# Vision transformer tower: probabilities times values in runs of 16 passes, another order of scores and maxima, and one wait fewer on VectorE

**Trace summary.** How to read it: one execution, slowest core, us unless ns; L and a number is a source line. 1 busy time by engine, 2 the same in 40 slices (tenths; PEclk the granted TensorE clock), 3 DMA queues, 4 the chain that set the end, 5 groups by cost and what they waited for, 6 DMA issues and landing times.

```text
span 4433.7 us, 118621 instructions
## 1 busy us (share of the span) xinstructions
PE 4136.1 (93%) x37256; PEld 2885.0 (65%) x37256; DVE 2843.0 (64%) x8798; ACT 2590.6 (58%) x6081; POOL 2115.8 (48%) x2759
## 2 busy tenths in 40 slices
PE   6999999999999999999999999999999999999986
PEld 4666666666666666666666666666666666666653
DVE  3666666666666666666666666666666666666662
ACT  1465565666566556566566556556656666656653
POOL 3444554544544544544544445445445445545532
PEclk7999999999999999999999999999999999999997
DMA  3345445445445545544544544544554454454431
GB/s 95 79 75 84 78 71 85 80 67 85 82 66 84 82 69 82 77 76 79 78 78 76 79 79 75 78 82 75 76 83 75 74 84 78 71 84 79 69 51 26
DMA packets 384896, 337.45 MB, mean 76 GB/s; under 512 B 51792, under 2 KB 376528, under 8 KB 376528
## 3 DMA queue, kind: packets, MB, share of 16 engines
q1 hardware_dynamic: 384848, 336.83, 46.2%
HBM read 81.23 MB, written 19.37 MB: 23 GB/s over the span
## 4 chain that ended last, share of the span: by engine, by line
PE 76%; ACT 8%; DVE 6%; issue 6%; POOL 3%; ACTq 0%; SPq 0%; DVEq 0%; DMA 0%; POOLq 0%
PE sc_bank L914 12%; PE mx_bank L892 12%; PE work L1021 11%; PE av_bank L935 10%; PE work L979 7%; PE work L990 6%; PE work L946 5%; PE work L935 5%; PE work L966 3%; PE work L1001 2%; DVE maxes L650 2%; PE work L1122 2%; ACT xn L550 2%; ACT probs L508 2%; ACT attT L497 1%
## 5 line engine op out<-in xcount | busy, mean ns | idle before, releaser
L650 DVE TENSOR_REDUCE maxes<-mx_bank 128x2 f32<-128x394 f32 (+1 forms) x3072 | 1644.9, 560 | 785.2 <-PE mx_bank L892 763.1
L508 ACT ACTIVATE probs<-sc_bank 128x394 f32<-128x394 f32 (+1 forms) x3072 | 1437.2, 499 | 477.5 <-PE sc_bank L914 470.0
L914 PE MATMUL sc_bank<-stack_q,stack_k 99*128 99x197 bf16 (+1 forms) x6144 | 1035.7, 251 | 62.8 <-ACT probs L508 58.8
L892 PE MATMUL mx_bank<-stack_k,stack_q 96*128 96x197 bf16 (+1 forms) x6144 | 1018.5, 252 | 64.3 <-DVE maxes L650 54.2
L380 POOL TENSOR_TENSOR parts<-rest,ones 128x394 bf16<-128x394 f32 x384 | 324.0, 844 | 1079.4 <-DVE rest L693 1079.4
L892 PEld LDWEIGHTS mx_bank<-stack_k,stack_q 96*128 96x128 bf16 (+1 forms) x6144 | 542.2, 106 | 422.8 <-issue 201.8
L914 PEld LDWEIGHTS sc_bank<-stack_q,stack_k 99*128 99x128 bf16 (+1 forms) x6144 | 532.4, 106 | 313.2 <-ACT probs L508 252.7
L1021 PE MATMUL work<-const,xin 128*128 128x192 f32 (+1 forms) x3072 | 544.9, 327 | 0.8 <-DVE down_b L640 0.7
L935 PE MATMUL av_bank<-probs,val 128*32 128x197 f32 x8192 | 528.2, 341 | 0.0
L1021 PEld LDWEIGHTS work<-const,xin 128*128 128x128 f32 (+1 forms) x3072 | 456.7, 166 | 28.4 <-issue 1.3
L693 DVE SCALAR_TENSOR_TENSOR rest<-work,const,parts 128x394 f32<-128x394 f32 x384 | 231.7, 616 | 333.6 <-ACT parts L524 333.6
(11 more groups left out here) (123 smaller groups left out, 6170.0 us busy)
## 6 DMA issues: line engine op xcount, KB each, us to landing
xin<-x_dram SPq DMA_DIRECT2D x64, 1182.0 KB, 5.2
stack_q<-parts SPq DMA_DIRECT2D x768, 98.5 KB, 3.6
stack_k<-parts SPq DMA_DIRECT2D x768, 98.5 KB, 4.9
stack_q<-parts SPq DMA_DIRECT2D x768, 49.2 KB, 4.4
stack_k<-parts SPq DMA_DIRECT2D x768, 49.2 KB, 2.4
out_dram<-res SPq DMA_DIRECT2D x64, 192.0 KB
out_dram<-res SPq DMA_DIRECT2D x64, 103.5 KB
const<-const_dram SPq DMA_DIRECT2D x1, 3683.0 KB, 11.8
```

The source lines that it names most:

```text
L508: nc.scalar.activation(probs[0:ROWS[T], q % 2, T, 2 * hp:2 * hp + 2, :], sc_bank[step % 2][0:ROWS[T], 0:2 * S].rearrange("p (h s) -> p h s ...
L650: nc.vector.tensor_reduce(maxes[0:ROWS[T], 2 * b + T, h:h + 2], mx_bank[step % 2][0:ROWS[T], 0:2 * S].rearrange("p (h s) -> p h s", h=2), ...
L892: last = nc.tensor.matmul(mx_bank[step % 2][0:ROWS[T], h * S:(h + 1) * S], part(stack_q[s], KS, h0 + h, b, COLS[T]), part(stack_k[s], KS, ...
L914: last = nc.tensor.matmul(sc_bank[step % 2][0:ROWS[T], h * S:(h + 1) * S], part(stack_k[s], KM, h0 + h, b, COLS[T]), part(stack_q[s], KM, ...
```

**Timings so far.**

- Median of 3 runs: 4431.18 us
- Profiled execution: time, span: 4435.49 us, 4433.7 us
- Mean granted clock of TensorE: 0.985
- TensorE matmul busy: 4136.1 us (93%), 37256 instructions
- VectorE busy: 2843.0 us (64%)
- ScalarE busy: 2590.6 us (58%)
- GpSimd busy: 2115.8 us (48%)
- Reductions for the maxima, L650: 3072, 560 ns each
- Exponentials, L508: 3072, 499 ns each
- Matmuls of probabilities times values, L935: 12288 passes, 805.1 us busy
- TensorE waiting for exponentials ahead of scores (L914): 58.8 us in 199 waits
- TensorE waiting for reductions ahead of maxima (L892): 54.2 us in 144 waits

**Reference program.**

```python
tokens = einsum('npi,di->npd', patches, W_map) + b_map          # and class token, positions
x = (tokens - mean) / sqrt(var + LN_EPS) * ln_w + ln_b          # over a whole image
q, k, v = (einsum('bshd,hed->bshe', xh, W) + b for W, b in ...) # per head
att = softmax(einsum('bshd,bthd->bhst', q, k) / sqrt(16))
h = tokens + einsum('bhst,bthd->bshd', att, v)
...
h = h + attn(layernorm(h))      # qkv = x @ w_attn + b_attn, 12 heads, softmax, @ w_proj + b_proj
h = h + ffn(layernorm(h))       # relu(x W1 + b1) W2 + b2, Wo + bo, normalised, * gamma + beta
```

**Change tried.** In a quarter the order on TensorE was: scores, maxima, scores, 8 passes of values, maxima, scores, maxima, scores, 8 passes of values. It becomes: scores, maxima, maxima, scores, maxima, scores, 16 passes of values, scores. The last scores of a quarter and the first of the next stand together. The last quarter's 16 passes, which stood together at the end of a core before, stay. On VectorE a wait for GpSimd's `shift` ahead of the first embedding addition is taken out; VectorE doesn't read `shift`.

```diff
                     row_aggregates(0, i, bst_done[0], mv_done[0])
-                if B.c1:
-                    dve.wait_ge(shift_done[0], i + 1)
                 if B.e:
...
                         b, h0, T = step_of(step)
-                        if maxima is not None and j > 0:
-                            for_maxima(maxima, AHEAD + 3 * q + j - 1)
                         if scores is not None:
...
                             last.then_inc(sc_full, 1)
-                        if scores is not None and q > 0 and j % 2 == 1:
-                            times_values(scores, q - 1, j // 2)
+                        if maxima is not None and j < 2:
+                            for n in ((0, 1), (2,))[j]:
+                                for_maxima(maxima, AHEAD + 3 * q + n)
+                        if scores is not None and q > 0 and j == 2:
+                            times_values(scores, q - 1)
                         between(step)
 
-            def times_values(scores, q, T):
-
+            def times_values(scores, q):
...
+                for T in range(2):
+                    for h in range(4):
+                        last = nc.tensor.matmul(
+                            av_bank[four % 2][2 * DH * h:2 * DH * (h + 1), b * S:(b + 1) * S],
+                            val[s][:, 2 * b + T, 4 * four + h, :], probs[:, q % 2, T, h, :],
+                            start=T == 0, stop=T == 1)
+                last.then_inc(av_full, 1)
...
                     attention_rows(B, s, 1, scores[2])
-                    times_values(scores, QUADS - 1, 0)
-                    times_values(scores, QUADS - 1, 1)
+                    times_values(scores, QUADS - 1)
```

More of the change, by code:

```diff
@@ L918, in core @@
                             last.then_inc(sc_full, 1)
-                        if scores is not None and q > 0 and j % 2 == 1:
-                            times_values(scores, q - 1, j // 2)
+                        if maxima is not None and j < 2:
[3 more added lines that the diff above has]
+                            times_values(scores, q - 1)
                         between(step)
-            def times_values(scores, q, T):
+            def times_values(scores, q):
                 s, u, number, lent = scores
                 four, b = divmod(q, IMGS)
[L928 to L939, removed]
+                pe.wait_ge(exp_done, STEPS * number + 4 * (q + 1))
+                if b == 0 and four != 1 and above(FOURS * number + four // 2):
+                    pe.wait_ge(av_read, FOURS * number + four // 2)
+                if b == 0 and four == 1 and above(lent):
+                    pe.wait_ge(read[LENT], lent)
+                for T in range(2):
[5 more added lines that the diff above has]
+                last.then_inc(av_full, 1)
             def attention_rows(B, s, four, number):
```

**After the run.** The edit cost 3.8% of the run time.

The changed kernel takes 4601.74 us (median of 4, 4597.32 to 4606.68) beside 4433.53 us for the kernel before (median of 4, 4431.14 to 4437.61): 1.0379 times as long, 95% interval 1.0361 to 1.0397. That is 168 us more where 79 us more were forecast, and outside the range given.

The account below looks back on a forecast made before the run. TensorE was taken to set the pace in the attention cores, held up by the maxima's two banks: near 0.7 us lost a core, 90 us in 128 cores, less about 10 us for the wait, giving 4510 us, range 4440 to 4570.

Parts of the forecast that it names:

- Joining two runs of 8 passes of values into one of 16: In the attention cores: 0.23 us less for each of 5 joined runs in 128 cores, 147 us if nothing waits.
- A plain round grows from 2.39 to 2.60 us: A quarter of a core: third maxima follow the first after 1.00 us; three plain rounds lose 0.2 us each.
- the round with the transposes: In each core: the transposes go into the gap left by the maxima's wait, giving about 0.3 us back.
- TensorE's own round: A quarter of a core in the new order, if TensorE alone set its length: 2.13 us.
- The head of each core: First two quarters of a core, short of other work: lose some 0.4 us by the same step between maxima.
- ScalarE has slack: In the attention cores: ScalarE has slack; no size given.
- The wait taken from VectorE: First embedding addition starts about 2 us earlier; may spare 0.1 to 0.2 us in each of 64 passes, about 10 us.
- The forecast's strongest rival: In most rounds VectorE frees the bank early enough or other work fills the gap: about 4300 us; faster had chance 0.17.

**Why the prediction was right in its direction and wrong in its size.**

The prediction said 4510 us (4440 to 4570), slower by 79 us; the kernel took 4601.7 us, slower by 168.

**The cause of the slowdown is where the maxima went.** The third pair of maxima of a quarter needs the bank of the first, which VectorE must have reduced, and only 0.5 us of other work was left between the two, where the reduction and its hand-overs need 1.0 us from start to start. A round (one quarter, four steps) grew by this from 2.39 to 2.63 us. With the run of 16 kept and the maxima put back to their old places, the kernel took 4441.6 us: 160 us less. With the maxima moved and two runs of 8 kept, it took 4704.6 us. With reductions over half of the columns, 356 ns instead of 560, the changed kernel fell by 149 us and the one before by only 54.

The mean granted clock of TensorE was 0.985 before and 0.986 after. The prediction's steps:

- *Joining two runs of 8 passes of values into one of 16 saves 0.23 us each time, 147 us in all, if nothing waits.* The size was right: with the maxima in their new places, a plain round took 2.87 us with two runs of 8 and 2.63 with one of 16, and the kernel 103 us less. With the maxima in their old places joining the runs saved nothing. That something would wait was foreseen, but only the maxima; the scores' wait wasn't (below).
- *A plain round grows from 2.39 to 2.60 us, because the third pair of maxima follows the first after 1.00 us, and the round with the transposes hides them in that gap.* Right: 2.62 to 2.63 us measured, 0.99 us from the first to the third maxima, and the transposes fell into the gap. Behind their first two quarters the first core lost 0.23 us and the second 0.54, where 0.3 were forecast. (TensorE's own round, forecast at 2.13 us, is 2.16 by the same rows; that changes nothing.)
- *The head of each core (its first two quarters) loses 0.4 us, and a core 0.7 us in sum.* This term was mis-sized, and it is the step that failed. The first core lost 0.99 us, 0.76 of them at its head; the second core lost 1.85 us, 1.31 of them at its head. Together the cores lost 2.84 us a pass instead of 1.4. At the head of the second core the estimate used the plain distance of 1.00 us between first and third maxima, but VectorE took up the first only behind an operation that waited for ScalarE, so the distance was 1.8 us and TensorE waited 1.13 us. The old order had 1.35 us of projection matmuls ahead of the second maxima, which covered it. With these matmuls moved ahead of the third maxima the kernel took 4519.1 us, 83 us less, and the head of the second core 6.37 us, beside 7.63 in the changed kernel and 6.32 in the old order. At the head of the first core, the bank of the second maxima was still held from the step before the core: with a maxima step just ahead, two more right behind the first scores wait at once (0.31 us in the trace; no run took this wait out).
- *ScalarE has slack.* Wrong as a statement on the joined run, though it took nothing from the forecast, since the maxima set the round. The slack was little: with the maxima put back, the round was 2.58 us and ended on an exponential, since no scores start during the 0.81 us of the run of 16 and their two banks then fill one after the other. TensorE waited 154 us for exponentials, after 59. So even with the maxima in their old places the joined run was worth nothing here: 4441.6 us beside 4415.1 with two runs of 8, the wait on VectorE taken out in both. The forecast's strongest rival, about 4300 us if VectorE freed the bank early enough or other work filled the gap, left this wait out too: with the short reductions in the changed kernel, which free the bank 0.2 us earlier, the round stopped at 2.42 us on an exponential, and the kernel took 4452.2 us.
- *The wait taken from VectorE lets the first embedding addition start about 2 us earlier and spares about 10 us.* Right in sign, too small in size: alone it gave 17.9 us (4415.1 us), 0.28 us a pass, and all of it lies in the stretch between the two cores. The addition started 1.66 us earlier there, and the reductions behind it 1.14 us; the third pair of maxima, which had waited for one of them, accounts for 0.14 us a pass. Where the rest arises wasn't separated.

In sums of runs: -18 us for the wait, +26 for the joined run, +160 for moving the maxima, 168 in all. Taken in the other order the last two are +289 for moving the maxima and -103 for joining the runs; neither has a price by itself. 83 us of the slowdown are the wait at the head of the second core.

The Trainium skill's page "Perfetto Trace Analysis", in its section "Matmuls", asks that independent matmul groups rotate through different PSUM banks, so that the evacuation of one overlaps the next one's matmuls. The traces agree, and give the limit here: with two banks in turn the overlap is whole only where a step and the next but one stand at least 1.0 us apart, the time that matmul, reduction and hand-over take. The same page of the Trainium skill, in its section "Optimization Strategy", says of a gap that repeats on the engine that should be full that it can mean too little PSUM for the next tile. The gap of every plain round, with 0.99 us between first and third maxima, fits that; but with the maxima in their old places the same two banks didn't hold the round up. A third bank for the maxima wasn't tried, as the kernel's eight banks all have a use.

**What to carry to other kernels.**

With two buffers, the distance between a step and the next but one on the fast engine must be at least matmul start to consumer start, plus the consumer's time, plus the way back (here 0.38 + 0.57 + 0.05 = 1.00 us for reductions); write this sum down for each kind of step before grouping work of one kind, since grouping shortens just that distance and lengthens the others. A saving on the busiest engine counts only if the round without it is still longer than every such loop: here TensorE alone would have needed an estimated 2.16 us (the old round's 2.39 less the 0.23 that joining saves), the scores' loop held it at 2.42 us (shorter reductions) or 2.58 (maxima in their old places), and the maxima's at 2.63. Look at the head of each stage by itself: there the consumer's queue holds other work, and matmuls that seem to stand in the way may be what covers it.

**What the hardware showed beyond that.**

Half the columns don't halve a reduction: 394 columns from PSUM took 560 ns and 198 took 356 ns, so about 150 ns don't depend on the length, an estimate that takes the time as linear between these two lengths (560 - 2 x 204, with 204 ns for 196 columns). The Trainium skill's page "VectorE: DVE Perf Modes", in its section on the perf-mode tier table, lists `tensor_reduce` at 1x, the mode without a speed-up, for bfloat16 and float32 from SBUF and for anything from PSUM. These reductions, float32 from PSUM, took 1.04 ns a column; no run here tried another type, so that they are all alike isn't shown.

TensorE's idle time in the list of waits grew by 95 us on reductions (54.2 to 149.6) while the kernel grew by 168. In a plain round of the changed kernel a pair of scores starts at 2287.75 us and the third maxima at 2288.17. Back to back, the next pair starts 0.17 us after such a pair, so there is a gap of 0.25 us; it carries no mark there, since the row of the scores reads 0.36 us, with a modelled tail, and spans most of it. The differences of start times show it.
